# Experts over a table of 208 tiles in place of 384 fixed ones, in a tower, attention and mixture-of-experts kernel

## The chip, the core and the metric

One core of one Trainium2 chip runs the whole program. The metric is the device time of one execution in microseconds (us), median of three runs. TensorE does matmuls into PSUM, VectorE (DVE) and ScalarE (ACT) do elementwise work, GpSimd (POOL) elementwise work and indirect DMAs, SyncE (SP) issues most other DMAs. Sixteen DMA engines move the data of all queues. All data are fp32 unless said otherwise.

## The reference

Three layers follow one another on tokens `x` of shape [8, 512], with a residual around the last two:

```python
h = tower(x)                          # 8 layers of two 3-tap convolutions of width 128, layer norms
h = h + attention(layernorm(h))       # 8 heads of 16, two softmax maps subtracted, group norm
h = h + ffn(layernorm(h))             # below; 4096 rows of 128 columns

logits = rows @ router_w.T + bias                       # 64 experts
p, i = top_k(softmax(logits), 6); p = p / (p.sum() + 1e-9)
# picks sorted by expert, in order of row; each expert keeps its first 768 (capacity), the rest is dropped
expert_out[e] = (silu(in_e @ w_gate[e].T) * (in_e @ w_up[e].T)) @ w_down[e].T    # width 128 -> 64 -> 128
out = shared_out + sum over kept picks of p * expert_out
```

`shared_out` is half the sum of two experts of the same widths that see every row.

## The kernel before

The program is three blocks of hand-written instruction streams, one stream an engine, with semaphores between them. The order in each stream is written out by hand.

**tower** (to 375 us of the span). Convolutions over eight sequences. SP loads tokens and weights, then the constants of the later blocks, and then fills the 49152 rows of `rows_x` in DRAM (64 experts of 768 slots) with zeros, 48 DMAs of 512 KB (L151 to L155).

**attention** (375 to 970 us). A software pipeline over t, the sequence, and four groups g of sixteen steps u. `M` steps take row maxima of the scores for a group, which SP carries through DRAM (L762, L765), `X` steps one later compute exponentials from `stack` (double buffer `stack[p]` over sequences), `T` the output projection, `R` the routing. Routing writes each row's slot numbers. For the first six sequences (`SPARSE`) POOL scatters each row to the six slots of its experts in `rows_x` (L1174, 144 indirect DMAs of 128 rows). `base1` gives an expert's first slot plus one; a dropped pick has slot number 0. At t = 8 and 9 the stage runs out: only the last scores and a chain of small operations are left.

**experts** (970 us to the end), in two stages.

The *expert stage* runs over 32 pairs of experts, each pair in two halves: 64 units v, each with three tiles of 128 rows of two experts, six tiles. SP loads a pair's 1536 rows (L1544, 768 KB), its gate and up weights `wgu` (L1548, 128 KB) and `wdn` (L1549, 64 KB) four pairs ahead. TensorE does in order for each unit `turn(v+2)` (six transposes, L1651), `up(v+1)` (gate and up, four matmuls of 384 columns, the two experts in the two column halves of the array, L1626), `down(v)` (six matmuls, the experts in the two row halves, L1636). ScalarE copies the transposed rows out (`take`, L1741) and applies Silu (`gate`, L1747). VectorE multiplies (`hidden`, L1793), copies results from PSUM (`leave`, L1802), and in its free time computes `shares`: three operations of 384 columns for each of 24 tiles of rows, that find the six probabilities of each row (L1812, L1816, L1819). SP writes 768 KB to `rows_y` a pair (L1571). POOL does nothing in this stage.

The *dense stage*: the last two sequences (`DENSE`) go through all 64 experts without routing, 66 steps of three matmul groups (L1690, L1691, L1699), with gates spread over 64 partitions by SP (L1565) and `wgu`, `wdn` loaded by pair. Beside it POOL gathers, for each of the 24 tiles of routed rows, six times 128 rows from `rows_y` (L1914, `got`, six tiles of buffers), VectorE multiplies each by its share and adds (`add_row`, L1848), SP stores the row tile (L1593). A dropped pick reads row 0, which is zero. The gathers wait until every `rows_y` write has landed. Two matmuls and more for each of the six routed sequences compute the shared experts in the same stage (L1707, L1708, L1713). At the end the dense results are transposed back and added (L1900).

The order on TensorE, and the wait of `down`:

```python
def body(i, last):
    for n in range(UB):
        if n + 2 < UB or not last:
            turn(i, n + 2)
        if n + 1 < UB or not last:
            up(UB * i + n + 1, (n + 1) % 2, ((n + 1) // 2) % AHEAD)
        down(UB * i + n, n % 2, n // 2)
```

Of the kernel before, what the change touches and what calls it, by code (L numbers as in the profile page):

```python
# [19 lines left out]
E, TOPK, CAP, FF = 64, 6, 768, 64  # L20
# [5 lines left out]
SPARSE = B - DENSE  # L26

# [6 lines left out]
def tower(nc, io, X, rows_x, later_loads, later_in, passed):  # L34
# [8 lines left out]
    with ExitStack() as ctx:  # L43
# [76 lines left out]
        def _(sp):  # L120
# [34 lines left out]
            sp.wait_ge(zeros_written, 16 * (E * CAP // (P * ZROWS))).then_inc(sp_passed, 1)  # L155
# [373 lines left out]
def attention_constants(nc, ctx):  # L529
# [3 lines left out]
              "lam": [P, 4, HEADS], "shw": [P, 2, 2 * FF], "shd": [P, D]}  # L533
# [3 lines left out]
def constant_loads(consts, io):  # L537

    ident, wproj, kbias, wv, wout, outb, gnw, grp, wrout, rbias, base1, tri_f, lam, shw, shd = consts
# [7 lines left out]
             (shw[:], io["shared_gu"]), (shd[:], io["shared_down"])]  # L547
# [8 lines left out]
consts_count = 16 * 23  # L556


def attention(nc, io, X, H2, Z2, picks, picked, dram, consts, consts_in, passed, over):
# [7 lines left out]
    with ExitStack() as ctx:  # L567
# [9 lines left out]
        ident, wproj, kbias, wv, wout, outb, gnw, grp, wrout, rbias, base1, tri_f, lam, shw, shd = consts  # L577
# [16 lines left out]
        stack = [[sb(f"stack{p}{j}", [P, HEADS, S], BF16) for j in range(4)] for p in range(2)]  # L594
# [73 lines left out]
            mask_cleared picks_kept""".split()  # L668
# [7 lines left out]
         macc_ready, t_chain2, rows_free, mask_cleared, picks_kept) = [sem(n) for n in names]  # L676
# [41 lines left out]
        def _(sp):  # L718
# [35 lines left out]
            def step(t, g, par):  # L754
                if has(t, g, "Mprev"):
# [28 lines left out]
        def _(pe):  # L784
# [43 lines left out]
            def step(t, g, par):  # L828
# [17 lines left out]
                for u in range(UNITS):  # L846
# [67 lines left out]
                    if has(t, g, "T"):  # L914
# [17 lines left out]
                        if (g, u) == (3, 13):  # L932
# [4 lines left out]
                            last.then_inc(y_done, 1)  # L937
                    b = t - 2
# [292 lines left out]
        def _(dve):  # L1231
# [74 lines left out]
            def step(t, g, par):  # L1306
                pn, pb, pg, pf = at(t, g, 3)
                mn = at(t, g, 1)[0]
                for u in range(UNITS):
# [18 lines left out]
                    if has(t, g, "T"):  # L1328
# [30 lines left out]
                        if (g, u) == (3, 15):  # L1359
                            dve.wait_ge(h2_ready, b + 1)  # L1360
                            for q in (0, 1):
                                dve.bn_stats(tstats[:, q, :], h2c[:, q, :])
                    b = t - 2
                    if has(t, g, "R"):
# [89 lines left out]
                        if (g, u) == (2, 0) and routed_to_slots(b):  # L1454
# [4 lines left out]
                            dve.scalar_tensor_tensor(out=sidx[:], in0=v8[:], scalar=-1.0, in1=none[:],  # L1459
# [6 lines left out]
TILES = CAP // P  # L1466
HALF = TILES // 2
COLS = HALF * P
# [3 lines left out]
def experts(nc, io, H2, Z2, picks, picked, dram, ident, shw, shd, out, passed):  # L1472

    with ExitStack() as ctx:  # L1474
# [143 lines left out]
        def _(pe):  # L1618
# [45 lines left out]
            def body(i, last):  # L1664
                for n in range(UB):
                    if n + 2 < UB or not last:
                        turn(i, n + 2)
# [332 lines left out]
```

## Time and profile before

| | us |
|---|---|
| median of three runs | 1390.89 (1390.37 to 1391.40) |
| the profiled execution, its own time | 1385.81 |
| its span | 1384.0 |
| TensorE busy | 1253.4 (91%) |
| VectorE busy | 1001.3 (72%) |
| POOL busy | 783.3 (57%) |
| ScalarE busy | 709.6 (51%) |

The span runs from the first to the last instruction. A busy TensorE is not TensorE at its peak, since ends of matmuls are modelled. Mean granted TensorE clock 0.962, where 1.00 is 2.4 GHz and 0.50 is 1.2 GHz.

### The profile page before, as it was taken

Reading aid. Unit: us, or ns where it says so; the run is one execution under the profiler, and the core shown is the slowest. Engines: PE = TensorE matmul, PEld = TensorE weight load, DVE = VectorE, ACT = ScalarE, POOL = GpSimd, SP = SyncE. Lnnn points to the kernel's source line nnn. Section 1 sums busy time; section 2 is a strip of 40 time slices with the busy share of each in tenths; the row PEclk is TensorE's granted clock in tenths of the full one; section 3 lists DMA queues with packets and bytes.
Section 4 is the critical chain, followed back from the end, with each engine's and each line's share of the span. In section 5 each row is a group of like instructions: output and inputs, shape, how many; then the busy total and the mean of one; then the engine's idle time right before and its main releaser. Section 6 shows DMA issues by size and latency. Waiting matters only on the chain. (4 is left out here: it accounts for less than half of the span.)

```text
span 1384.0 us, 26337 instructions
## 1 busy us (share of the span) xinstructions
PE 1253.4 (91%) x8116; PEld 756.4 (55%) x8116; DVE 1001.3 (72%) x2235; ACT 709.6 (51%) x1426; POOL 783.3 (57%) x895
## 2 busy tenths in 40 slices
PE   6999999999927999899999998983899999999994
PEld 5999999999912333333333332332555555444442
DVE  6677777777628889898989897963477764677775
ACT  3655555555523777676767776671444444222221
POOL 2988888888725134877778786461000000677774
PEclk9999999999967999999999999996899999999997
DMA  7970000000043432516151514000788887567797
GB/s 203 406 312 1 0 0 0 0 0 0 1 105 78 96 93 60 143 43 150 45 141 34 134 50 112 10 9 0 270 284 285 282 286 246 171 188 185 192 168 94
DMA packets 98285, 168.79 MB, mean 122 GB/s; under 512 B 18607, under 2 KB 59958, under 8 KB 94998
## 3 DMA queue, kind: packets, MB, share of 16 engines
q1 hardware_dynamic: 88982, 152.17, 35.3%
q0 software_dynamic: 9216, 15.58, 6.8%
q8 instruction: 40, 0.66, 0.2%
q14 instruction: 47, 0.39, 0.1%
HBM read 95.97 MB, written 74.97 MB: 124 GB/s over the span
## 5 line engine op out<-in xcount | busy, mean ns | idle before, releaser
L1315 DVE TENSOR_REDUCE nm<-ps_m 128x1 f32<-128x512 f32 x512 | 339.1, 680 | 63.9 <-PE ps_m L855 60.7
L1044 ACT ACTIVATE ex<-ps_e 128x512 f32<-128x512 f32 x512 | 287.0, 598 | 129.2 <-PE ps_e L870 127.8
L1914 POOL DMA_INDIRECT got<-expert_out,idx x144 | 141.3, 981 | 260.0 <-DMA expert_out<-yt 216.5
L855 PE MATMUL ps_m<-stack 96*128 96x512 bf16 x512 | 198.8, 393 | 37.0 <-DMA stack<-parts_scratch 18.2
L870 PE MATMUL ps_e<-stack 98*128 98x512 bf16 x512 | 195.5, 384 | 9.0 <-ACT ex L1044 6.2
L1174 POOL DMA_INDIRECT dispatched<-R,sidx x144 | 142.1, 987 | 64.7 <-issue 46.0
L184 POOL TENSOR_TENSOR z_tower<-y_tower,rstd 128x512 f32<-128x512 f32 x128 | 133.1, 1040 | 56.5 <-DVE rstd L467 52.5
L855 PEld LDWEIGHTS ps_m<-stack 96*128 96x128 bf16 x512 | 51.5, 101 | 185.5 <-DVE nm L1315 131.9
L842 PE MATMUL ps_o<-ex,Vx 128*32 128x512 f32 x1024 | 138.9, 614 | 4.2 <-ACT OT L1050 3.4
L350 ACT ACTIVATE sq<-y_tower 128x512 f32<-128x512 f32 x128 | 80.8, 631 | 105.5 <-DVE y_tower L455 105.5
L455 DVE TENSOR_TENSOR y_tower<-y,both 128x512 f32<-128x512 f32 x128 | 88.3, 690 | 60.7 <-PE y L281 56.2
L462 DVE TENSOR_REDUCE sumsq<-sq 128x4 f32<-128x512 f32 x128 | 87.7, 685 | 37.3 <-ACT sq L350 37.3
L1773 ACT ACTIVATE act_g<-pg 128x512 f32<-128x512 f32 x66 | 39.4, 597 | 132.5 <-PE pg L1691 132.5
L870 PEld LDWEIGHTS ps_e<-stack 98*128 98x128 bf16 x512 | 49.8, 98 | 80.4 <-ACT ex L1044 61.8
L234 PE MATMUL t<-ident_t,z_tower 128*128 128x128 f32 x544 | 81.9, 274 | 5.0 <-DVE z_tower L445 2.6
L1793 DVE TENSOR_TENSOR hid<-pu,act_g 128x384 f32<-128x384 f32 x64 | 35.5, 555 | 70.3 <-ACT act_g L1747 70.2
L1741 ACT ACTIVATE xT<-px 128x384 f32<-128x384 f32 x128 | 56.1, 488 | 55.9 <-PE px L1651 55.7
L272 PE MATMUL y<-conv_w,pair 128*128 (+1 forms) x512 | 78.1, 275 | 0.0
L1636 PEld LDWEIGHTS py<-wdn,hid 64*128 64x128 f32 x768 | 47.8, 187 | 39.2 <-issue 39.2
L1864 DVE TENSOR_TENSOR hid<-hid,act_g 128x512 f32<-128x512 f32 x66 | 45.7, 692 | 30.7 <-ACT act_g L1773 30.7
L234 PEld LDWEIGHTS t<-ident_t,z_tower 128*128 128x128 f32 x544 | 64.1, 142 | 6.0 <-DVE z_tower L445 3.1
L272 PEld LDWEIGHTS y<-conv_w,pair 128*128 128x128 f32 x512 | 67.2, 192 | 0.0
(259 smaller groups left out, 2783.3 us busy)
## 6 DMA issues: line engine op xcount, KB each, us to landing
dispatched<-zrow SPq DMA_DIRECT2D x48, 512.0 KB, 5.7
rows<-dispatched SPq DMA_DIRECT2D x32, 768.0 KB, 5.2
expert_out<-yt SPq DMA_DIRECT2D x32, 768.0 KB, 3.8
gates_spread<-dense_gates SPq DMA_DIRECT2D x128, 128.0 KB
stack<-parts_scratch SPq DMA_DIRECT2D x32, 384.0 KB, 6.9
parts_scratch<-parts SPq DMA_DIRECT2D x30, 384.0 KB, 2.5
stack<-parts_scratch SPq DMA_DIRECT2D x32, 256.0 KB, 6.0
wgu<-in_experts_gu SPq DMA_DIRECT2D x64, 128.0 KB, 2.0
```

Of the source, the lines that this page charges most:

```text
L184: pool.tensor_tensor(z[:, c % RING], y[:, c % RING], rstd[:, c % RING, :].unsqueeze(2).to_broadcast([P, QT, D]), ALU.mult).then_inc(z_read ...
L234: last = pe_.transpose(dst[:, q * P:(q + 1) * P], src[:, q, :], ident[:])
L272: last = pe_.matmul(mid[:, h, :], pair[:, s, h * P:(h + 1) * P], W[:, layer, n, 1, :], start=True, stop=True)
L455: dve.tensor_tensor(y[:, c % RING].rearrange("p (e h) d -> p e (h d)", e=2), ps_y[c % 2][:].rearrange("p (e h) d -> p e (h d)", e=2), both ...
L462: dve.tensor_reduce(sumsq[:, c % RING, :], sq[:, c % 2, :].rearrange("p (q d) -> p q d", q=QT), AX.X, ALU.add).then_inc(sumsq_ready, 1)
L842: last = pe.matmul(ps_o[32 * j:32 * j + 32, :], Vx[p][:, c, 2 * gg + j % 2, :], ex[:, 4 * (c % 2) + j, :], start=(c == 0), stop=(c == QT - 1))
L855: pe.matmul(ps_m[M_BANK[u]][:], stack[par][2 * mp_][0:KT, h, q * P:(q + 1) * P], stack[par][2 * mp_ + 1][0:KT, h, :], start=True, stop=Tru ...
L870: pe.matmul(ps_e[u % 2][:], stack[p][2 * m_ + 1][0:KM, h, c * P:(c + 1) * P], stack[p][2 * m_][0:KM, h, :], start=True, stop=True).then_in ...
L1044: act.activation(ex[:, 4 * (c % 2) + u % 4, :], ps_e[u % 2][:], ACT.Exp, scale=float(HD) ** -0.5).then_inc(exp_done, 1)
L1174: pool.indirect_dma_start(dram["rows_x"], bass.IndirectOffsetOnAxis(ap=sidx[:, q, k:k + 1], axis=0), R[par][:, q, :], None, bounds_check=E ...
L1315: dve.tensor_reduce(nm[:, g % 2, u:u + 1], ps_m[M_BANK[u]][:], AX.X, ALU.max, negate=True).then_inc(max_ready, 1)
L1914: pool.indirect_dma_start(got[m % NG][:, k, :], None, dram["rows_y"], bass.IndirectOffsetOnAxis(ap=idx[:, m, k:k + 1], axis=0)).then_inc(g ...
```

## The change

The expert stage no longer works through all six tiles of every expert. From the counts of picks by expert, a table is computed in attention at t = 8: how many tiles of 128 rows each expert has, and for each of 208 table entries which expert it belongs to (`taken_by`) and where its rows lie. 208 is the most tiles that 18432 picks on 64 experts can fill. Four entries make a quad; there are 52 quads, v = 0 to 51. Entries past the last filled tile name expert 63, read the last four rows of `rows_x` in all lanes, and write to rows of `rows_y` behind the others.

- POOL fetches a quad's 512 rows by one indirect DMA (128 lanes of four rows, 2 KB each) and writes them by another (`fetch`, `put_back`), in place of SP.
- The gate, up and down weights of all 64 experts are loaded once, at the end of attention, into the memory of `stack` (twice 4 MB). VectorE copies the gate and up weights of a quad's four experts into `gu` (`pick_gate_up`), ScalarE the down weights into `dn` (`pick_down`), each after it has loaded four expert numbers into registers.
- TensorE does a quad with four transposes, eight matmuls of 128 columns for `up` (column halves) and sixteen for `down` (32 output lanes each, row halves and column quarters).
- Half of the shares (tiles 0 to 11) stay in the expert stage, one operation in three of four quads; the others go to the first 36 steps of the dense stage.
- The dense stage takes gate and up weights from the held ones and loads only `wdn`.
- `rows_y` grows to 76800 rows and is filled with zeros too, 75 DMAs more.
- All loops of the stage are unrolled.

```diff
+QUADS = -(-((SPARSE * S * TOPK + E * (P - 1)) // P) // 4)
+TILES = 4 * QUADS
...
             sp.wait_ge(zeros_ready, 1).then_inc(sp_passed, 1)
-            filled = rows_x.rearrange("(a p r) c -> a p (r c)", p=P, r=ZROWS)
-            with sp.Fori(0, E * CAP // (P * ZROWS)) as i:
-                sp.dma_start(filled[i], zrow[:]).then_inc(zeros_written, 16)
+            for filled in (rows_x, rows_y):
+                count = filled.shape[0] // (P * ZROWS)
+                filled = filled.rearrange("(a p r) c -> a p (r c)", p=P, r=ZROWS)
+                with sp.Fori(0, count) as i:
+                    sp.dma_start(filled[i], zrow[:]).then_inc(zeros_written, 16)
...
+                if (t, g) == (B - 1, 2):
+                    sp.wait_ge(smm_done, 4 * UNITS * (B - 1))
+                    for w in range(2):
+                        sp.dma_start(gate_up[:, w], io["experts_gu"][:, w]).then_inc(weights_in[0], 16)
+                if (t, g) == (B, 2):
+                    sp.wait_ge(smm_done, 4 * UNITS * B)
+                    for lane in range(2):
+                        sp.dma_start(downs[FF * lane:FF * lane + FF], io["experts_dn"]).then_inc(weights_in[1], 16)
...
+            def up(v):
+                pe.wait_ge(x_out, v + 1)
+                pe.wait_ge(gu_picked, v + 1)
+                if v >= 2:
                     pe.wait_ge(hid_ready, v - 1)
                 for w, ps in enumerate((ps_g, ps_u)):
+                    for a in range(4):
+                        lane, pair = a % 2, a // 2
+                        last = pe.matmul(ps[v % 2][FF * lane:FF * lane + FF, pair * P:(pair + 1) * P],
+                                         gu[v % 2][:, a, FF * w:FF * w + FF], xT[v % 2][:, a * P:(a + 1) * P],
+                                         start=True, stop=True)
                 last.then_inc(gu_done, 1)
+            def down(v):
                 pe.wait_ge(hid_ready, v + 1)
+                pe.wait_ge(dn_picked, v + 1)
+                if v >= 2:
+                    pe.wait_ge(y_ready, v - 1)
+                for n in range(CHUNK):
+                    for a in range(4):
+                        lane, pair = a % 2, a // 2
+                        at = pair * P + n * LANE
+                        last = pe.matmul(ps_y[v % 2][LANE * a:LANE * a + LANE, n * D:(n + 1) * D],
+                                         hid[FF * lane:FF * lane + FF, v % 2, at:at + LANE],
+                                         dn[v % 2][FF * lane:FF * lane + FF, pair, :], start=True, stop=True)
                 last.then_inc(down_done, 1)
...
+            for v in range(QUADS):
+                if v + 2 < QUADS:
+                    turn(v + 2)
+                if v + 1 < QUADS:
+                    up(v + 1)
+                down(v)
...
+            def pick_gate_up(v):
+                _, taker = nc.values_load_multi_w_load_instructions(
+                    taken_by[0:1, 4 * v:4 * v + 4], engines=[mybir.EngineType.DVE], min_val=0, max_val=E - 1,
+                    skip_runtime_bounds_check_because="a count of up to 64 experts, limited to 63 where it is written")
+                if v >= 2:
+                    dve.wait_ge(gu_done, v - 1)
+                for a in range(4):
+                    last = dve.tensor_copy(gu[v % 2][:, a].rearrange("p (w f) -> p w f", w=2).unsqueeze(2),
+                                           gate_up[:, :, bass.ds(taker[a], 1), :])
+                last.then_inc(gu_picked, 1)
...
+            def leave(v):
                 dve.wait_ge(down_done, v + 1)
+                if v >= AHEAD:
+                    dve.wait_ge(y_written[v % AHEAD], 16 * (v // AHEAD))
+                dve.tensor_copy(yt[v % AHEAD][:], ps_y[v % 2][:]).then_inc(y_ready, 1)
...
+            pick_gate_up(0)
+            pick_gate_up(1)
+            hidden(0)
+            for v in range(QUADS):
+                if v + 1 < QUADS:
+                    hidden(v + 1)
+                leave(v)
+                if v + 2 < QUADS:
+                    pick_gate_up(v + 2)
+                if v % 4 and v // 4 < SPARSE_TILES // 2:
+                    shares(v // 4, v % 4 - 1)
...
                 dense_hidden(n)
+                if n < 3 * SPARSE_TILES // 2:
+                    shares(SPARSE_TILES // 2 + n // 3, n % 3)
...
+            def fetch(v):
+                if v >= RING:
+                    pool.wait_ge(x_turned, v - RING + 1).then_inc(pool_passed, 1)
+                pool.indirect_dma_start(rows[v % RING], None, rows_x,
+                                        bass.IndirectOffsetOnAxis(ap=read_from[:, v:v + 1], axis=0)
+                                        ).then_inc(rows_in[v % RING], 16)
+            def put_back(v):
+                pool.wait_ge(y_ready, v + 1).then_inc(pool_passed, 1)
+                pool.indirect_dma_start(rows_y, bass.IndirectOffsetOnAxis(ap=written_to[:, v:v + 1], axis=0),
+                                        yt[v % AHEAD][:], None, bounds_check=E * CAP // CHUNK + TILES * LANE,
+                                        oob_is_err=False).then_inc(y_written[v % AHEAD], 16)
+            for v in range(RING):
+                fetch(v)
+            for v in range(QUADS):
+                if v + RING < QUADS:
+                    fetch(v + RING)
+                put_back(v)
```

## Rows read from the trace of the kernel before

**Rows 1.** Stretches: busy us by engine (instructions), granted clock, DMA share, GB/s.
```profile
971.00:978.00 7.00, 4.06 (x18) 2.69 (x16) 0.00 (x0) 2.66 (x5) 0.00 (x0) 0.50 0.96 313
978.00:1178.40 200.40, 199.06 (x1654) 118.87 (x1654) 130.48 (x263) 87.32 (x190) 0.00 (x0) 0.99 0.80 278
1178.40:1364.00 185.60, 184.90 (x466) 84.54 (x466) 127.95 (x263) 43.59 (x73) 137.56 (x141) 1.00 0.76 175
```
**Rows 2.** The chain that ended last, in order of time: start, us, what.
```profile
975.04 3.03 PE px L1651 x12
...
982.99 0.87 PE py L1636 x12
...
1172.90 0.87 PE py L1636 x12
...
1179.41 0.86 PE pg L1691 x2
```
**Rows 3.** Timeline of TensorE in one unit of the expert stage.
```profile
983.79 0.87 PE L1651 MATMUL px<-ident,rows 128*128 128x128 f32 x6
984.59 0.87 PE L1626 MATMUL pg<-xT,wgu 128*64 128x384 f32 x4
...
986.03 0.38 PE L1636 MATMUL py<-wdn,hid 64*128 64x128 f32 x2
```
**Rows 4.** Gathers; then DMA issues at 1183:1250; then DMA at 1360:1369.
```profile
L1914 POOL DMA_INDIRECT got<-expert_out,idx x144: 940/945/1232, 1183.8 to 1367.7; - x144
...
gates_spread<-dense_gates SPq DMA_DIRECT2D x46, 128.0 KB
...
got<-expert_out,idx POOLq DMA_INDIRECT x52, 3.2
...
q0 software_dynamic: 223, 0.47, 88.3%
...
got<-expert_out,idx POOLq DMA_INDIRECT x7, 8.8
```
**Rows 5.** Timeline at the end of the dense stage.
```profile
1364.32 0.68 DVE L1864 TENSOR_TENSOR hid<-hid,act_g 128x512 f32<-128x512 f32 x1
...
1365.06 0.30 PEld L1699 LDWEIGHTS py<-hid,wdn 128*128 128x128 f32 x2 [2.59 <-DVE hid L1864]
...
1377.38 0.35 DVE L1848 SCALAR_TENSOR_TENSOR res<-got,share,H 128x128 f32<-128x128 f32 x1 [3.35 <-DMA got<-expert_out,idx]
```
**Rows 6.** Timeline where the expert stage passes into the dense stage.
```profile
1177.42 0.94 PE L1636 MATMUL py<-wdn,hid 64*128 64x128 f32 x12 [1.34 <-DVE yt L1802]
...
1178.39 1.02 DVE L1802 COPY yt<-py 128x384 f32<-128x384 f32 x2 [1.12 <-PE py L1636]
```
**Rows 7.** Timeline of TensorE in attention: packed and short matmuls.
```profile
699.83 1.06 PE L842 MATMUL ps_o<-ex,Vx 128*32 128x512 f32 x8
...
928.95 0.20 PE L959 MATMUL psC<-Macc,ones 128*128 128x64 bf16 x1
...
929.33 0.19 PE L962 MATMUL psC<-M,tri 128*128 128x64 bf16 x1
```
**Rows 8.** A VectorE cast (busy us, mean ns), SP's register work, smallest DMA.
```profile
L1787 DVE CAST idx<-picked 128x192 int32<-128x192 f32 x1 | 0.2, 183 | 0.0
L1571 SPq FUSED_REGOPS  x28: 46/51/57, 988.2 to 1156.5; - x28
gb<-in_L_tok_b SPq DMA_DIRECT2D x2, 4.0 KB, 1.7
```
**Rows 9.** SP's queue: the zero fill, and one transfer of row maxima.
```profile
L154 SPq DMA_DIRECT2D dispatched<-zrow x48: 332/822/1265, 32.4 to 91.0; - x48
...
903.26 0.32 SPq L762 DMA_DIRECT2D maxima_scratch<-mp  x1
```
**Rows 10.** VectorE lines: ns min/median/max.
```profile
L1378 DVE TENSOR_SCALAR R<-h2c,tmv,trstd x4: 334/402/782, 954.6 to 955.9; 128x128 f32<-128x128 f32 x4
L1848 DVE SCALAR_TENSOR_TENSOR res<-got,share,res x120: 338/343/352, 1197.8 to 1379.3; 128x128 f32<-128x128 f32 x120
```

More of the change, by code:

```diff
@@ L1618, in _, with turn @@
         def _(pe):
-            def up(v, half, par):
-                pe.wait_ge(x_out, 2 * v + 2)
-                if not (isinstance(v, int) and v < 2):
+            def turn(v):
+                pe.wait_ge(rows_in[v % RING], 16 * (v // RING) + 16)
+                if v >= 2:
+                    pe.wait_ge(x_out, v - 1)
+                for n in range(CHUNK):
+                    last = pe.transpose(ps_x[v % 2][:, n * P:(n + 1) * P], rows[v % RING][:, n * D:(n + 1) * D], ident[:])
+                last.then_inc(x_turned, 1)
@@ L1628, in up @@
                 last.then_inc(gu_done, 1)
-            def down(v, half, par):
+            def down(v):
                 pe.wait_ge(hid_ready, v + 1)
-                if not (isinstance(v, int) and v == 0):
-                    pe.wait_ge(y_ready, 2 * v)
-                for k in range(HALF):
-                    for j in range(2):
-                        last = pe.matmul(ps_y[j][:, k * P:(k + 1) * P],
-                                         hid[FF * j:FF * j + FF, half, k * P:(k + 1) * P],
-                                         wdn[par][FF * j:FF * j + FF, :], start=True, stop=True)
-                last.then_inc(down_done, 1)
@@ L1641, in turn @@
-            def turn(i, n):
-                v, half, par = UB * i + n, n % 2, (n // 2) % AHEAD
-                if half == 0:
-                    pe.wait_ge(rows_in[par], LOADS * (i + n // UB) + LOADS)
-                for j in range(2):
-                    m = 2 * v + j
-                    if not (isinstance(m, int) and m < 2):
-                        pe.wait_ge(x_out, m - 1)
-                    for k in range(HALF):
-                        last = pe.transpose(ps_x[j][:, k * P:(k + 1) * P],
-                                            rows[par][:, j, half * HALF + k, :], ident[:])
-                    last.then_inc(x_turned, 1)
+                pe.wait_ge(dn_picked, v + 1)
@@ L1658, in _ @@
                 last.then_inc(gates_turned, 1)
[L1659 to L1661 removed]
             pe.wait_ge(gates_copied, DENSE)
[L1664 to L1667, printed above, removed]
[L1668 to L1674 removed]
+            turn(0)
+            turn(1)
+            up(0)
+            for v in range(QUADS):
[4 more added lines that the diff above has]
+                down(v)
             def dense_up(n):
@@ L1821, in _ @@
-            hidden(0, 0)
-            def body(i, last, with_shares):
-                for n in range(UB):
-                    if n + 1 < UB or not last:
-                        hidden(UB * i + n + 1, (n + 1) % 2)
-                    leave(i, n)
-                    if n % 2 and with_shares:
-                        shares(AHEAD * i + n // 2)
-            body(0, False, True)
-            with dve.Fori(1, SPARSE_TILES // AHEAD) as i:
-                body(i, False, True)
-            for i in range(SPARSE_TILES // AHEAD, PAIRS // AHEAD):
-                body(i, i == PAIRS // AHEAD - 1, False)
@@ L1907, in _ @@
             for par in range(AHEAD):
[L1908 removed]
+                pool.wait_ge(y_written[par], 16 * len(range(par, QUADS, AHEAD)))
             for m in range(SPARSE_TILES):
```

306 lines of the change are left out of this document (176 added, 130 removed).

## The prediction

> **What bounds the kernel now.** I read the stretches of the span first, because the change lies in three stages with different limits. The reader is to see that TensorE is busy 199 of 200 us in the expert stage and 185 of 186 in the dense stage behind it, while VectorE and ScalarE have room in both and POOL does nothing in the first [rows 1]. The chain of waits says the same: in the expert stage it returns every 3.11 us to the same group, the twelve instructions of L1636 (an fp32 matmul is two instructions in the trace), from 982.99 to 1172.90 without a break and 64 units in all [rows 2]. A unit is six tiles (three of each of two experts), so a tile costs 0.52 us. The timeline of one unit shows its parts: `turn` 0.80, `up` 1.44, `down` 0.87 us, with nothing between them [rows 3]. All waiting is in the other engines' shadow.
>
> At the end the bound changes hands. POOL's 144 gathers go out 1.29 us apart from 1183.8 on; one of the first 52 lands 3.2 us after its issue, one of the last 8.8, and by then their queue alone holds the DMA engines busy for 88% of the time at 0.47 MB in 9 us [rows 4]. VectorE waits for the last of them at 1377.4 [rows 5]. The inputs explain the growth: by the reference's own routing the six routed sequences put up to 2736 rows on one expert of capacity 768, so 6515 of the 18432 picks are dropped and all of these gather row 0, none of them in the first six tiles of rows, about seven in ten near the end. The same routing gives a second number that matters: only 113 tiles hold rows. The 208 of the change are the worst case; 95 of them, quads 29 to 51, compute nothing that is used.
>
> **The expert stage after.** A plain ratio (208 of 384 tiles at 0.52 us) would give 108 us in place of 200. I do not take it, because the new order of work closes a loop. `up(v+2)` waits for `gu_picked`; VectorE writes that in `pick_gate_up(v+2)`, which stands behind `leave(v)`, which waits for `down(v)`; and `down(v+1)` stands behind `up(v+2)` on TensorE. So one quad costs down, leave, picks and up in series, and only `turn`, `hidden`, the shares and all of ScalarE lie beside them. The terms:
>
> - Start of `down` to start of `leave`: before, twelve instructions take 0.97 us when the engine stood free [rows 6], of which twelve times 53 ns is 0.64 (two instructions of 512 columns take 0.86 [rows 2], so 128 columns 107 ns, and two row halves work at once) and the rest, 0.33, start and drain. Now 32 instructions on four separate squares. Four column groups at once do work in this kernel: L842's eight instructions of 512 columns take 1.06 us with their drain, where one after the other would be 3.4 [rows 7]. 128 columns want at least a quarter of 107, 27 ns; the closest pace of any instructions here is 12 in 0.38 us, 32 ns [rows 7]. 32 times 0.029 (between the two) + 0.33 = 1.25 us.
> - `leave`, 512 columns from PSUM: 0.68, as L1864 [rows 5].
> - Four picks, SBUF to SBUF, 128 columns each. The nearest row is L1787, a cast of 192 columns in 0.183, less than one column per cycle would take (two copies of 384 columns from PSUM take 1.02 [rows 6]); I take 0.15 for the last and 0.15 for the pace of the three before, since each first needs register work, 51 ns on SP's queue [rows 8]. Sum 0.60. The bounds are 0.45 and four times the 0.34 of an addition of 128 columns [rows 10], 1.36.
> - The four expert numbers come into registers first. No row shows a sequencer reading a memory. Below: four register operations, 0.2 us, hidden in `leave`. Above: the fastest small DMA, 1.7 us [rows 8], of which `leave` hides 0.68, so 1.0. I take 0.10 exposed, near the lower end, because the read needs no descriptors and starts while the copy of `leave` still runs; if it were made four times in series, it would be far outside.
> - Picks to `up`: 0.06 [rows 5].
> - `up`, sixteen instructions of 128 columns, two column halves at once: before, eight of 384 columns, 1.28 by the column count, took 1.44 [rows 3]; now 0.86 + 0.16 = 1.02.
>
> Sum 3.71 us a quad (3.4 with every lower bound, 5.4 with both upper ones). The other engines fit in it: TensorE works 0.6 + 1.02 + 1.1 = 2.7; ScalarE moves 512, 256 and four times 128 columns, as many as VectorE, and its loads; VectorE 0.68 + 0.60 + 0.42 for `hidden` + 0.55 of shares in three of four quads, 2.1; POOL two issues of 1.29. A fetch is issued behind `put_back(v-1)` and is needed two quads later, so it may take 2 x 3.71 - 2.2 = 5.2 us to land; gathers land in 3.2 [rows 4], and four times the bytes should add less than 2.
>
> The stage follows so. The first `down` comes at 981.5: before it was 982.99 [rows 2]; four of the twelve first transposes go, 1.0 us at the low clock, a third of the first `up` there, which takes about twice the 1.44, 0.9, and 0.6 of the next `turn` and `up`; POOL's slower issue and a wider first copy give back 1.0. 50 intervals of 3.71, then 2.2 for the last two `down` without picks: 981.5 + 185.5 + 2.2 = 1169.2. Before, the dense stage began at 1178.4 [rows 1]. That is -9.2 us.
>
> **The other parts.** The zero fill grows from 48 to 123 transfers of 512 KB; before, they were issued by 91 us, in a tower that lasts to 375, and nothing waits for them [rows 9]: 0, and some 100 us of slack would have to go first. The weights, twice 4 MB: the first is issued at about 891, when the scores of the seventh sequence end, ahead of a small transfer of row maxima at 903 on the same queue [rows 9]; at the 278 GB/s of [rows 1] it is through by 906, and the scores that need those maxima start near 913. The second runs from 938 to about 955 under the serial tail, and the stage begins at 970. Seven small matmuls and ten VectorE operations for the table of tiles fall among ScalarE's exponentials: +0.5. In the dense stage 32 loads of 128 KB go; 36 share operations of 0.55 come to VectorE, which is busy 128 of 186 us [rows 1]. In steps 6 to 35 VectorE then has 2 x 0.69 + 2 x 0.34 + 0.55 and five gaps of 0.035, 2.79 us a step against TensorE's three times 0.86 [rows 2]; the shared experts add more to TensorE than to VectorE, so TensorE ends about 4 us later, and the last four tiles' additions, which waited for gathers anyway, absorb it: 0. The gathers start behind a last `put_back` that POOL itself must issue, 1.3 us where SP took 0.4: +1.0. Sum: -9.2 + 0.5 + 1.0 = -7.7 us against the profiled execution (span 1384.0, its time 1385.8). The median of the runs is 1390.9; with the same difference that is **1383 us**. The change pays while a quad costs less than 3.86 us. That is only 0.15 above my sum, and this is the weak spot of the forecast. About 0.2% (2.8 us) can be told from no change here.
>
> **Rivals.**
>
> *Slower: the picks collide with POOL.* `put_back(v)` becomes due in the same instant as `pick(v+2)`, both behind `leave(v)`. VectorE's one-source operations of the trace vary widely where POOL works: L1378 takes 334 to 782 ns for the same 128 columns [rows 10]. If a pick waits out one POOL issue (0.94, [rows 4]) in each quad, a quad costs 4.65 and the time is 1383 + 47 = 1430. It decides from 0.15 us a quad on. Against it: L1848's additions ran beside 144 gathers at 338 to 352 ns. But they are additions, no copies [rows 10]. The Trainium skill (SBUF — State Buffer, Who interferes with whom) says that fp32 copies within SBUF on VectorE take a port pair exclusively which GpSimd needs to write DMA descriptors, and that whoever starts first blocks the other. By that rule the collision comes each quad; the trace has the spread but no such pair.
>
> *Slower: the register reads and slow picks.* With 0.5 us exposed and picks at 0.25 each a quad costs 4.5: 1423. The chain would show TensorE waiting for `gate_up_picked` and gaps without a releaser ahead of the first pick. The Trainium skill (DMA: Bandwidth & Descriptors, Latency and other measured facts) puts a floor of about 600 ns under a register load; one of those would just hide in `leave`, four would not, and the sum by it would be the same or 80 us more.
>
> *Slower: the empty quads.* 23 quads fetch the same last 2 KB of rows in all 128 lanes. Late gathers, seven in ten on one row, move about 52 GB/s with the DMA engines 88% busy [rows 4]; at that rate 256 KB take 5.0 us, +1.3 in 23 quads: 1414. It decides from 4.0 us a fetch on. Against it: each spread reads one 2 KB row 64 times over, 46 of them with 128 KB in 67 us, beside all else [rows 4].
>
> *Slower: TensorE idles a third of each quad and loses its clock.* The granted clock is 0.50 where it is busy 4 of 7 us, and 0.99 in the full stage [rows 1]. At half the clock the loop costs over 5.5 us: above 1470.
>
> *Faster: no serial loop*, TensorE paces at 2.8 us: 1338. I see nothing in the order that allows it.
>
> **How the numbers follow.** The loop as summed, 3.45 to 3.8 us: 0.43, 1370 to 1388. The same loop at 3.8 to 3.92, no change to be told: 0.13. Collision 0.14, register reads and slow picks 0.17, empty quads 0.05, clock 0.04, TensorE's pace 0.04. Faster 0.47, same 0.13, slower 0.40. The range leaves out the clock, TensorE's pace and the worst of the collision and of the loads: 1366 to 1428. The likeliest case alone has 1370 to 1388.
>
> **What would show it.** Right: `down` groups 3.7 us apart, TensorE idle about 1 us ahead of each `up` with VectorE's pick as releaser, picks near 0.15 us, dense stage beginning near 1169 and lasting about 206. Wrong: picks over 0.3 us or uneven (collision); a gap before the first pick (loads); TensorE waiting on DMA into the rows from quad 29 on (empty quads); a granted clock below 0.9 between 980 and 1170; or TensorE without gaps.

## The result, and the profile after

The kernel after takes 1371.5 us (median of four, 1370.8 to 1373.6) against 1390.8 before: ratio 0.9863, 95% interval 0.9846 to 0.988. A later set of both kernels on another chip gives 1374.7 against 1388.9: 0.9888, 0.9872 to 0.9903. The gain is 14 to 19 us, where 7.7 was forecast: right in direction and inside the range, but about half of what was measured.

| profiled execution | before | forecast | after |
|---|---|---|---|
| first `down` | 982.9 | 981.5 (+0.5) | 982.3 |
| first `down` to dense stage | 195.4 | 187.7 | 180.85 |
| start of the dense stage | 1178.3 | 1169.2 (+0.5) | 1163.15 |
| from there to the end | 205.7 | 206.6 | 206.75 |
| span | 1384.0 | 1376.3 | 1369.9 |
| its own time | 1385.8 | 1378.1 | 1371.8 |

Two stretches of the kernel after, the expert stage and all behind it (columns as in [rows 1]):

```profile
982.30:1163.15 180.85, 136.47 (x2662) 106.76 (x2660) 101.05 (x338) 112.01 (x305) 97.00 (x98) 1.00 0.44 146
1163.15:1369.90 206.75, 187.24 (x480) 85.87 (x476) 153.27 (x327) 44.18 (x74) 145.88 (x146) 0.96 0.69 144
```

Against [rows 1] TensorE is no longer full in the expert stage: 136 of 181 us. No engine is over 76% busy, so the stage is bound by an order, not by an engine. The granted clock stays at 1.00 all the same. One quad in the timeline answers to [rows 3]:

```profile
992.90 1.08 PE L1706 MATMUL py<-down_picked,hid 64*32 64x128 f32 x32
993.01 0.38 ACT L1797 ACTIVATE act_g<-pg 128x256 f32<-128x256 f32 x1 [1.20 <-PE pu L1692]
993.43 0.43 DVE L1863 TENSOR_TENSOR hid<-pu,act_g 128x256 f32<-128x256 f32 x1 [1.18 <-ACT act_g L1797]
993.46 0.97 POOL L1979 DMA_INDIRECT X<-dispatched,X  x1 [0.30 <-issue]
993.47 1.27 ACT L1807 ACTIVATE down_picked<-stacks 64x128 f32 x4
...
993.91 0.66 PE L1681 MATMUL px<-ident,X 128*128 128x128 f32 x4
994.08 0.69 DVE L1870 COPY yt<-py 128x512 f32<-128x512 f32 x1 [0.23 <-PE py L1706]
994.68 0.62 DVE L1855 COPY gate_up_picked<-stacks 128x128 f32 x4
994.76 0.60 ACT L1789 ACTIVATE X<-px 128x512 f32<-128x512 f32 x1
...
995.38 0.45 PEld L1692 LDWEIGHTS pg<-X,gate_up_picked 128*64 128x64 f32 x8 [1.05 <-ACT X L1789]
...
995.68 1.01 POOL L1985 DMA_INDIRECT expert_out<-yt,X  x1 [1.25 <-DVE yt L1870]
...
996.43 1.08 PE L1706 MATMUL py<-down_picked,hid 64*32 64x128 f32 x32
```

Read it along the loop: `down` 992.90, `leave` 994.08, picks 994.68 to 995.30, `up` 995.38, next `down` 996.43: 3.53 us. The name in brackets at 995.38, ScalarE's copy of transposed rows, is not what `up` waited for: that copy (994.76 to 995.36) is of the rows transposed at 993.91, which by the code only the `up` after this one needs. It happens to end 0.02 us ahead of `up`, the picks 0.08 us.

The register load, which no trace of before had, stands on VectorE's queue; first its row, then that of the picks' register work, then the picks (ns min/median/max):

```profile
L1849 DVEq TENSOR_LOAD <-X x52: 339/344/599, 970.9 to 1157.9; - x52
...
L1855 DVEq FUSED_REGOPS  x208: 57/57/71, 971.6 to 1158.7; - x104
L1855 DVE COPY gate_up_picked<-stacks x208: 216/221/240, 971.7 to 1158.9; 128x128 f32 x104
```

The 52 `leave` follow each other 3.53 to 3.57 us apart while rows flow, with four at 3.75 to 3.77, and 3.50 at the end. In three of those four the picks take 0.86 or 0.88 us in place of 0.62; in the first of them the first pick starts 0.86 after `leave` in place of 0.61. The mean interval from the first `down` (982.30) to the 51st (1160.21) is 3.56.

TensorE's waits for fetched rows are small, but all 20 come from 1075 us on, which begins with the transposes of quad 29, the first empty one; 0.2 of each is the gap that stands before every group of transposes. The dense stage answers to [rows 4, 5] (waits: total, times, longest; gathers: ns):

```profile
PEld px L1681 <- DMA X<-dispatched,X: 5.2, 20, 0.7
```
```profile
L2004 POOL DMA_INDIRECT stacks<-expert_out,idx x144: 940/945/1630, 1168.4 to 1355.2; - x144
```
```profile
DVE res L1914 <- DMA stacks<-expert_out,idx: 7.1, 2, 4.1
```

The gathers begin 5.2 us after the dense stage, as before (5.5), and the last are waited for once more.

### The profile page after: what moved, and what is told of

The parts are those of the page before. It is cut to its first block and busy times, and to the rows that moved or that the text cites. A ratio compares the mean times of both kernels' runs of the same rounds, so it can differ in the third digit from the quotient of the medians.

```text
span 1369.9 us, 28882 instructions
## 1 busy us (share of the span) xinstructions
PE 1197.7 (87%) x9169; PEld 748.7 (55%) x9169; DVE 989.2 (72%) x2365; ACT 737.2 (54%) x1546; POOL 889.8 (65%) x999
## 5 line engine op out<-in xcount | busy, mean ns | idle before, releaser
L875 PE MATMUL ps_m<-stacks 96*128 96x512 bf16 x512 | 200.6, 397 | 35.8 <-DMA stacks<-parts_scratch 17.1
L890 PE MATMUL ps_e<-stacks 98*128 98x512 bf16 x512 | 195.0, 383 | 8.2 <-ACT ex L1081 5.7
L2004 POOL DMA_INDIRECT stacks<-expert_out,idx x144 | 144.1, 1001 | 46.1 <-issue 43.6
L875 PEld LDWEIGHTS ps_m<-stacks 96*128 96x128 bf16 x512 | 51.8, 102 | 185.5 <-DVE nm L1352 131.1
L1985 POOL DMA_INDIRECT expert_out<-yt,X x52 | 52.9, 1018 | 74.8 <-DVE yt L1870 73.5
L890 PEld LDWEIGHTS ps_e<-stacks 98*128 98x128 bf16 x512 | 49.8, 98 | 78.3 <-ACT ex L1081 59.3
L1863 DVE TENSOR_TENSOR hid<-pu,act_g 128x256 f32<-128x256 f32 x52 | 22.1, 425 | 75.1 <-ACT act_g L1797 75.1
L1692 PE MATMUL pg<-X,gate_up_picked 128*64 128x128 f32 x416 | 34.8, 286 | 42.8 <-ACT X L1789 40.2
L1807 ACT ACTIVATE down_picked<-stacks 64x128 f32 x208 | 64.1, 308 | 5.8 <-issue 0.3
```

The costliest lines, as they stand in the source:

```text
L875: pe.matmul(ps_m[M_BANK[u]][:], stack[par][2 * mp_][0:KT, h, q * P:(q + 1) * P], stack[par][2 * mp_ + 1][0:KT, h, :], start=True, stop=Tru ...
L890: pe.matmul(ps_e[u % 2][:], stack[p][2 * m_ + 1][0:KM, h, c * P:(c + 1) * P], stack[p][2 * m_][0:KM, h, :], start=True, stop=True).then_in ...
L1692: last = pe.matmul(ps[v % 2][FF * lane:FF * lane + FF, pair * P:(pair + 1) * P], gu[v % 2][:, a, FF * w:FF * w + FF], xT[v % 2][:, a * P:( ...
L1807: last = act.activation(dn[v % 2][at, a // 2, :], downs[at, bass.ds(taker[a], 1), :].rearrange("p a d -> p (a d)"), ACT.Copy)
L2004: pool.indirect_dma_start(got[m % NG][:, k, :], None, dram["rows_y"], bass.IndirectOffsetOnAxis(ap=idx[:, m, k:k + 1], axis=0)).then_inc(g ...
```

## The experiments

Besides the time, each profile gives two lengths that do not depend on attention: E, first `down` to the first matmul of the dense stage, and D, from there to the end of the span. The kernel after has E 180.9, D 206.8.

**The kernel before once more.** 

> The kernel before, unchanged. The forecast took its profiled execution (1385.8) for one that lies 5.0 us under the median for no reason of the kernel's, and carried the 5.0 over to the kernel after; that one's profiled execution took 1371.8 and lies 0.3 above its median. Theory: the 5 us are time that most executions of the kernel before really spend and the profiled one did not, and a second profiled execution near 1390.8 shows in which stage: I expect it in the last part of the expert stage or the end of the dense stage, where the DMA engines are busiest (0.79 and 0.76), 4 to 6 us longer than in the first profile. Rival: it is spread over all stages by the granted clock, under 1 us in each. Time 1390 to 1391.5 either way.

Measured: 1388.7 (ten executions, 1385.2 to 1392.8) beside 1387.9 for the same kernel as reference. The profiled execution:

```profile
985.86 0.94 PE L1636 MATMUL py<-wdn,hid 64*128 64x128 f32 x12
...
1181.22 1.12 PE L1690 MATMUL pu<-Z,shw 128*128 128x512 f32 x2
```

First `down` 2.9 us later than in the first profile, E 195.4 as there, D 206.0 against 205.7. Both my theory and the rival were wrong: the spread arises ahead of the expert stage, in stages that the change hardly touches. Part of it can be placed. From the first profile to this one the same instructions of attention fall 2.3 us further behind between 842 and 892 us; in the two profiles of the kernel after it is 4.2 us. In the later profile of each pair the granted clock is lower in that stretch (860 to 880 us: 0.91 against 1.00, and 0.74 against 1.00). What lets the clock fall in one execution and not in another is not shown.

**The fetch two quads further ahead.** 

> The kernel after, with POOL fetching two quads further ahead of put_back. Theory (the loop down, leave, picks, up paces the quads at 3.53): the twenty short waits of TensorE for fetched rows go, 1 to 2 us in all, time 1369.5 to 1371.5. Rival (the fetch paces the stage as well, since fetch(v+4) stands behind put_back(v-1)): the period falls below 3.5 us and the time below 1368.

```diff
-            for v in range(RING):
+            for v in range(RING + 2):
                 fetch(v)
             for v in range(QUADS):
-                if v + RING < QUADS:
-                    fetch(v + RING)
+                if v + RING + 2 < QUADS:
+                    fetch(v + RING + 2)
                 put_back(v)
```

Measured: 1372.0, E 180.9, D 206.1. TensorE's waits for rows are gone, and still the expert stage is no shorter. The fetch does not pace the kernel after.

**The picks first.** 

> The kernel after, with VectorE's pick_gate_up(v+2) ahead of hidden(v+1) and leave(v), so that leave and picks are no longer in series with down and up. If that loop alone sets 3.53 us: the period falls to what TensorE or POOL needs, 2.6 to 2.8, and the time to 1327 to 1336. If the fetch stands right behind it as the next bound (a fetch is issued 4.1 us after the start of down(v-1), lands 3.4 to 4 us later, and turn(v+4) comes two periods and 1.0 us after that start): 2T + 1.0 = 4.1 + 3.7, T = 3.4, TensorE waits for fetched rows ahead of most turns, and the time is 1364 to 1371. If ScalarE's take is what up waits for, as the chain of waits of the kernel after names it: 1371, no change.

```diff
             for v in range(QUADS):
+                if v + 2 < QUADS:
+                    pick_gate_up(v + 2)
                 if v + 1 < QUADS:
                     hidden(v + 1)
                 leave(v)
-                if v + 2 < QUADS:
-                    pick_gate_up(v + 2)
```

Measured: 1353.1, ratio to before 0.9753 (0.9727 to 0.9779), E 161.6. The picks are the cause; ScalarE's `take`, which was not moved, is not. But the quads come unevenly, 2.62 to 4.93 us apart, because rows are late now (waits, then one place in the timeline):

```profile
PEld px L1681 <- DMA X<-dispatched,X: 36.5, 41, 2.5
```
```profile
1003.99 1.08 PE L1706 MATMUL py<-down_picked,hid 64*32 64x128 f32 x32
1007.31 0.66 PE L1681 MATMUL px<-ident,X 128*128 128x128 f32 x4 [2.24 <-DMA X<-dispatched,X]
```

So the second bound is where I put it, but looser: a mean of 3.17 against 3.4. My 1364 was 11 us too high.

The empty quads show here. The intervals have a mean of 3.11 us in the filled quads and 3.31 in the empty ones. Where TensorE waits for rows, it has them 3.6 us after the fetch was issued in filled quads (15 quads, 3.2 to 4.7) and 4.2 us in empty ones (21 quads, 3.8 to 5.0). First quad 28, the last with rows, then quad 32, fetch and transposes:

```profile
1055.66 0.98 POOL L1979 DMA_INDIRECT X<-dispatched,X  x1 [0.30 <-issue]
...
1059.38 0.66 PE L1681 MATMUL px<-ident,X 128*128 128x128 f32 x4 [0.77 <-DMA X<-dispatched,X]
```
```profile
1068.95 0.98 POOL L1979 DMA_INDIRECT X<-dispatched,X  x1 [0.30 <-issue]
...
1073.39 0.66 PE L1681 MATMUL px<-ident,X 128*128 128x128 f32 x4 [1.54 <-DMA X<-dispatched,X]
```

So an empty quad's fetch is slower by about 0.6 us. It reads the same 2 KB in all lanes, but no run isolates whether that is the reason.

**Both edits.** 

> Both edits together. If VectorE's loop is the first bound and the fetch the second: period 2.6 to 2.8, time 1327 to 1336, POOL's two issues (2.6 us) or TensorE (2.6) the next bound. If ScalarE's take is the bound: 1370 to 1371. If the picks, now beside POOL's issues, collide with them, they take 0.9 us more in some quads and the period stays above 3: 1345 or more.

Measured: 1327.1 (1324.6 to 1330.4), ratio to before 0.9558 (0.9526 to 0.959), E 133.25, D 206.8. The chain of waits of this kernel has TensorE alone:

```profile
1040.09 1.01 PE py L1706 x32
1041.10 0.59 PE px L1681 x4
1041.68 0.59 PE pg L1692 x8
1042.27 0.44 PE pu L1692 x8
1042.71 1.01 PE py L1706 x32
```

2.62 us a quad, in all but the last interval. POOL's issues stand beside the picks, one place in the timeline:

```profile
1044.09 0.98 POOL L1979 DMA_INDIRECT X<-dispatched,X  x1 [0.30 <-issue]
...
1044.85 0.62 DVE L1855 COPY gate_up_picked<-stacks 128x128 f32 x4
...
1045.39 1.01 POOL L1985 DMA_INDIRECT expert_out<-yt,X  x1 [0.32 <-issue]
```

Picks beside an issue take 0.62 as in the kernel after; in about every fourth quad, where no share lies between `leave` and them, 0.78. A pick never waits out an issue. POOL follows itself at 1.31 us an issue, 2.62 for two: it is as full as TensorE, and which of the two sets the pace no run tells.

**The kernel after once more.** 

> The kernel after, unchanged, beside the kernel before on one chip. The kernel before has taken 1385.2 to 1392.8 from one execution to the next, and its two profiles differ by 3.0 us at the start of the expert stage and by under 0.2 us in either stage behind it. If that spread belongs to attention, which both kernels share, the kernel after spreads by as much, and the medians lie 14 to 17 us apart, a ratio of 0.988 to 0.990; the forecast's sum was 7.7. If the 19 us between the first medians are the change's own, the ratio is again 0.986.

Measured: 1374.7 (1370.5 to 1380.4), ratio 0.9888, as expected if the spread belongs to what both kernels share. The profiled execution took 1380.4: first `down` at 989.96, 7.7 us later than in the other profile, with E 181.1 and D 207.5. Over the eleven profiles of kernels with the new attention and prologue the first `down` lies between 980.1 and 990.0, mean 984.7; the two of before have 982.9 and 985.9.

**The shares ahead of the picks.** 

> The kernel after, with the shares of a quad (0.55 us of VectorE in three of four quads) moved ahead of the picks. If the loop down, leave, picks, up sets the period, all of it lands on it: 36 quads of 3.54 + 0.55, 20 us more, 1390 to 1393, as slow as the kernel before. If up waits for ScalarE's take, as the chain names it, the picks have 0.1 us of slack at most or none: 16 us or more as well, but the picks' delay would show first in a take that does not move.

```diff
                 leave(v)
+                if v % 4 and v // 4 < SPARSE_TILES // 2:
+                    shares(v // 4, v % 4 - 1)
                 if v + 2 < QUADS:
                     pick_gate_up(v + 2)
-                if v % 4 and v // 4 < SPARSE_TILES // 2:
-                    shares(v // 4, v % 4 - 1)
```

Measured: 1389.4, ratio to before 1.0 (0.9987 to 1.0013), E 195.5. A quad with a share takes 3.97, one without 3.54:

```profile
1005.52 0.69 DVE L1870 COPY yt<-py 128x512 f32<-128x512 f32 x1 [0.23 <-PE py L1706]
1006.13 0.55 DVE L1879 TENSOR_TENSOR same<-picks,picked 128x384 f32<-128x384 f32 x1
1006.19 0.60 ACT L1789 ACTIVATE X<-px 128x512 f32<-128x512 f32 x1
1006.60 0.63 DVE L1855 COPY gate_up_picked<-stacks 128x128 f32 x4
...
1007.29 0.45 PEld L1692 LDWEIGHTS pg<-X,gate_up_picked 128*64 128x64 f32 x8 [1.53 <-ACT X L1789]
```

The trace still names ScalarE's copy as releaser, which ended at 1006.79, half a microsecond before `up`; the picks end at 1007.23. The order of one instruction undoes the whole gain. Each row also starts 0.08 before the one above it on VectorE ends: the share puts 0.47 between `leave` and the picks, not its 0.55, and the quad is 0.43 longer. So the 20 us that I expected were 15.

**No register load.** 

> The kernel after, with VectorE copying the gate and up weights of a fixed expert (the quad's number, modulo 64) in place of those of the expert in the table, so that it reads no register from memory and does no register work ahead of its picks; the routed experts' gate and up weights are then wrong, everything else is as before. The forecast put 0.10 us a quad on the load and said that register work spaces the picks 0.15 us. The load takes 0.34 us on VectorE's queue, under the 0.69 of leave: if it is hidden and the columns set the pace of the picks (128 columns, 0.13 us), nothing changes, 1370 to 1372. If the load delays the first pick, 5 us less; if register work spaces them, 0.05 to 0.1 us less for each of four picks, 10 to 20 us less.

```diff
-                _, taker = nc.values_load_multi_w_load_instructions(
-                    taken_by[0:1, 4 * v:4 * v + 4], engines=[mybir.EngineType.DVE], min_val=0, max_val=E - 1,
...
+                taker = [v % E for _ in range(4)]
...
-                                           gate_up[:, :, bass.ds(taker[a], 1), :])
+                                           gate_up[:, :, taker[a]:taker[a] + 1, :])
```

Measured: 1374.8 (1369.3 to 1377.0), E 180.0, D 208.1. In the timeline nothing moved:

```profile
995.18 0.69 DVE L1868 COPY yt<-py 128x512 f32<-128x512 f32 x1 [0.23 <-PE py L1706]
995.79 0.62 DVE L1853 COPY gate_up_picked<-stacks 128x128 f32<-128x128 f32 x4
```

0.61 from `leave` to the picks and 0.62 for four picks, with or without loads and register work. E is 0.9 shorter, and one difference explains it: none of the 50 intervals is 3.75, where the kernel after has four. There are three with all shares in the stage and two with none. So these rare pauses at the picks go with the register loads and register work on VectorE's queue; by which mechanism I did not test.

**Room for 120 tiles.** 

> The kernel after with room for 120 tiles in place of 208, which is enough for these inputs (113 tiles hold rows) but not for all; the 36 parts of shares are spread over the 30 quads. If an empty quad costs what a full one does: 22 x 3.54 = 78 us less, 1291 to 1296. If empty quads were slower for reading one row in all lanes: more than 82 us less. If cheaper: less than 70.

 The edit is `QUADS = 30` and the spread of the shares.

Measured: 1295.1 (1293.8 to 1296.0), E 102.1. E is 78.7 us shorter for 22 quads, 3.58 each: in this loop an empty quad costs what a full one does, because it has time for the slower fetch.

**All shares in the expert stage.** 

> The kernel after with all 72 parts of shares (0.55 us each) back in the expert stage, spread over the 52 quads, none in the dense stage. VectorE has 1.18 us free ahead of each hidden and 0.55 more where a part stood, so two parts still lie beside TensorE's work: the period stays at 3.54. In the dense stage VectorE loses 20 us of work beside TensorE, which the forecast put at 4 us of TensorE's end that the gathers absorb: the time stays within 1 us of the kernel after, 1370 to 1376. If the half in the dense stage did cost time, this one is 3 us faster or more.

```diff
-                if v % 4 and v // 4 < SPARSE_TILES // 2:
-                    shares(v // 4, v % 4 - 1)
+                for i in range(72 * v // QUADS, 72 * (v + 1) // QUADS):
+                    shares(i // 3, i % 3)
...
-                if n < 3 * SPARSE_TILES // 2:
-                    shares(SPARSE_TILES // 2 + n // 3, n % 3)
```

Measured: 1371.3 (1370.7 to 1371.7), E 180.6, D 204.4. Two shares in a quad cost nothing there. Without shares the dense stage is shorter than in the kernels that keep 36 parts in it (D 205.7 to 208.1), a cost that the forecast put at nothing. The time alone does not show it: ratio 0.9881, against 0.9863 and 0.9888 for the kernel after.

**All shares in the dense stage.** 

> The kernel after with all 72 parts of shares in steps 0 to 35 of the dense stage, two a step. By the forecast's sum VectorE then has 2.79 + 0.55 = 3.34 us a step where TensorE needs 2.58, in 30 steps with additions and 6 without: TensorE ends 15 to 22 us later than in the kernel after, of which the wait for the last gathers hides up to 8: 8 to 16 us slower, 1380 to 1390. In the expert stage nothing changes (3.54 us a quad). If VectorE catches up, under 3 us.

Two parts in each of the 36 steps. Measured: 1378.8 (1375.2 to 1379.6), E 180.3, D 211.3: D is 4.5 us more than in the kernel after, not 8 to 16. VectorE now holds TensorE up (in the kernel after the same wait is 2.6 us in 5 times):

```profile
PEld py L1748 <- DVE hid L1928: 20.5, 27, 1.4
```

But the stage ends with the last gathers here too, and those are late because POOL's issues take longer: up to 1.63 us, here as in the kernel after. With all shares early they stay at 1.23 or less:

```profile
L2002 POOL DMA_INDIRECT stacks<-expert_out,idx x144: 940/947/1233, 1170.5 to 1354.7; - x144
```

**Both edits and one part of shares in every quad.** 

> Picks first and the fetch two quads ahead, and with them one part of shares in every quad (52) and 20 in the dense stage. VectorE's work in a quad, 0.61 + 0.54 + 0.47 + 0.34 us at the pace at which one instruction follows another, 2.0 us, stays under the 2.62 of the quad: expert stage 133.3 us as in the kernel with both edits. The dense stage loses 16 of the 36 parts; with all 36 gone it was 2.5 us shorter, so about 1 us less, 205.5 to 206: 1 us of gain, less than executions differ, and to be read from the stages alone. Rival: a part a quad makes VectorE the bound, period over 2.7, expert stage 137 us or more.

```diff
-                if v % 4 and v // 4 < SPARSE_TILES // 2:
-                    shares(v // 4, v % 4 - 1)
+                shares(v // 3, v % 3)
...
-                if n < 3 * SPARSE_TILES // 2:
-                    shares(SPARSE_TILES // 2 + n // 3, n % 3)
+                if n < 3 * SPARSE_TILES - QUADS:
+                    shares((QUADS + n) // 3, (QUADS + n) % 3)
```

Measured: 1327.4 (1321.3 to 1329.9), ratio to before 0.9555 (0.9537 to 0.9573), E 133.2, D 206.1. VectorE keeps up. D lies within what kernels with 36 parts in the dense stage show (205.7 to 208.1), so this cannot be told from the kernel with both edits. Either is 3.3% faster than the kernel after by the ratios to before (0.956 to 0.989).

## Why the prediction was right and where it was wrong

**The serial loop: right.** Down, leave, picks and up pace the quads; everything else lies beside them. The kernel with the shares ahead of the picks lengthened it and paid (3.97), the kernel with the picks first took two links out and was paid (2.62, once the fetch was out of the way too).

**The loop's sum: this step failed.** 3.71 us was forecast, 3.53 measured.

| term | forecast | measured |
|---|---|---|
| start of `down` to start of `leave` | 1.25 | 1.18 |
| `leave` until the first pick starts | 0.68 + 0.10 | 0.60 |
| four picks | 0.60 | 0.62 |
| picks to `up` | 0.06 | 0.08 |
| `up` to `down` | 1.02 | 1.05 |

Two errors make the 0.18 us, and a third is made up for by the small excess of the other terms. The exposed 0.10 of the register load is not there: the load takes 0.34 on the queue, starts with `leave` and is over before it; the kernel without loads has the same 0.61. And `leave` was charged with its busy time, 0.68, where the path has the time from its start to the next start, 0.61. The trace of before shows that difference: two copies of 384 columns take 1.02 together [rows 6], though each alone is busy for 0.55, so the second starts 0.08 before the first ends. I read the 1.02 for its rate per column and not for its overlap. The Trainium skill (VectorE: DVE Perf Modes, Two Vector instructions with no wait between them) says that a held instruction starts only when every earlier one has finished, and ties being held to operands that start in another group of 32 partitions than those before. The copy and the picks both work on all 128, and the trace agrees, with 0.61 against 0.69. The third is the 32 `down` instructions with their drain, 0.07 too long.

The break-even was 3.86 a quad, so an error of 0.18, 5% of the sum, doubled the gain: 50 quads make 9.0 us of it. Against that stand four longer quads and quads of 3.54 to 3.57 (mean 3.56 where 3.53 was summed, +1.4) and the end of the stage, 2.94 in place of 2.2 (+0.7). Together the expert stage is 6.85 us shorter than forecast.

**The offset of the profiled execution: a second error, of method.** I carried the 5.0 us between the profiled execution and the median of before over to the kernel after, whose profiled execution lies 0.3 above its median. That is the other 5 us between 7.7 and 19.4. The kernel before spreads over 1383.8 to 1392.8 in five sets, the first `down` of like kernels over 10 us. Neither 19.4 nor 14.1 is exact; what can be told apart is by stage: E -14.5, D about +1, and ahead of the stage no difference that the spread would show.

**The first `down` and attention.** 982.3 against 982.0 with the half microsecond of attention: within that spread, so neither shown nor refuted. The same holds for the weights' 8 MB ahead of small transfers and for the zero fill; a kernel without the zero fill wasn't run.

**The dense stage: right in length, by cancelling.** 206.75 against 206.6. The gathers start as late behind the stage's start as before (5.2, before 5.5), so POOL's own last `put_back` cost nothing to be seen where I gave it 1.0. The shares, which I put at 0, do cost time, and not on the path that I gave them. I had TensorE end about 4 us later and the wait for the gathers absorb it. TensorE's last product for the dense experts ends 186.7 us after the start of the stage with 36 parts there and with none, and 187.9 in the first profile of before. What moves is the issue of the last gather, again counted from the start of the stage:

| parts of shares in the dense stage | last gather issued | D |
|---|---|---|
| 0 (before) | 189.4 | 205.7, 206.0 |
| 0 (all shares early) | 189.4 | 204.4 |
| 20 (both edits, one part a quad) | 190.8 | 206.1 |
| 36 (the kernel after) | 192.0 | 206.8, 207.5 |
| 72 (all shares late) | 196.5 | 211.3 |

Single issues of POOL take up to 1.63 us when shares stand on VectorE beside them, and at most 1.23 when none do. One such place in the kernel after:

```profile
1208.46 1.62 POOL L2004 DMA_INDIRECT stacks<-expert_out,idx  x1 [0.30 <-issue]
1208.71 0.55 DVE L1879 TENSOR_TENSOR same<-picks,picked 128x384 f32<-128x384 f32 x1
```

So 36 parts delay the last gather by 2.6 us, and 72 by 7.1. That VectorE's shares lengthen POOL's issues is shown by moving them; how they do it is not. Nor is the number of parts all: the other kernels with 36 have 192.0 as well, but the one without register loads has 193.3, with D 208.1.

**Rivals.**

*Picks against POOL:* in the kernel after they never meet. `put_back` starts 0.9 us after `leave` ends (995.68), when the picks are done, and the fetch before it is over at 994.43; my rival had both due in the same instant. Where they do meet, in the kernel with both edits, a quad is 2.62 all the same. The Trainium skill (SBUF — State Buffer, Who interferes with whom) has one of the two block the other for its whole length where the copy runs in a two-port mode. Whether the picks run in such a mode no run shows; four in 0.62 beside issues of 1.0 show no such block, and at most 0.16 us in one quad of four has no cause that I know. The two engines do get in each other's way in the dense stage, as shown above, with POOL as the one that loses time.

*Register reads:* wrong as above. The Trainium skill (DMA: Bandwidth & Descriptors, Latency and other measured facts) has a floor of about 600 ns for a register load; here it takes 0.34 us for four numbers, 0.60 only once. The measurement decides.

*Empty quads:* the mechanism is there, its price is not. My sign for it, TensorE waiting on DMA into the rows from quad 29 on, did appear, and an empty quad's fetch takes 4.2 us where the rival had 5.0 and a filled one 3.6. In the kernel after it costs next to nothing (a mean interval of 3.57 in empty quads, 3.55 in filled ones), since the transposes come 3.98 us after the fetch is issued. That is less than the 5.2 that I gave it: the fetch goes out 4.1 us after the start of a `down`, and its transposes start two quads and 1.0 us after that same start, 2 x 3.53 + 1.0 - 4.1. Once the picks were first it did cost, 0.2 us a quad.

*The clock:* 1.00 through the stage at 75% of TensorE busy.

*TensorE's pace:* not in this kernel, but it was one reordering and one deeper fetch away, at 2.62 (forecast 2.7 to 2.8).

## What to carry to other kernels

Where engines close a loop, sum it from start to start, not from busy times, and compare the error of each term with the distance to break-even times the number of turns. An instruction on such a loop that doesn't need the one ahead of it belongs ahead: moving the picks by two places and the fetch by two quads was worth about three times the change itself (E 180.9 to 133.2, where the change made 14.5). Look for the second bound before moving the first: the fetch alone gave nothing, the picks alone 19.3 of the 47.6.

When work moves to an engine with room, look also at what the engine beside it does: the shares found room on VectorE in the dense stage and cost POOL 2.6 us, and POOL's gathers end the program.

Separate a gain by stages before comparing medians; here the start of the expert stage moved by up to 10 us from one execution to the next, while the length of that stage repeated to 0.2 in like kernels.

## What was unexpected

- Reading four numbers into registers costs 0.34 us on VectorE's queue (0.31 on ScalarE's) and runs beside the instruction that the engine is executing.
- VectorE's shares lengthened single gather issues of POOL from 0.95 to as much as 1.63 us in the dense stage, while picks and POOL's issues ran side by side in the expert stage at 0.62 for four picks in three of four quads.
- TensorE kept a granted clock of 1.00 with 25% of the stage idle in gaps of about 1 us, where it had 0.53 between 970.8 and 982.3, after a stretch (930 to 970) in which it was busy for 17.8 of 40 us.
- 512 rows written to or read from 128 places of 2 KB by one indirect DMA cost POOL 1.31 us an issue, hardly more than 128 rows of 512 bytes (1.29), and those written land in 2.7 to 4.1 us in the kernel after.
